# A state recurrence's B and C broadcast by TensorE in place of a DMA, its product with C moved to VectorE, and smaller moves between engines

### What is the reference?

```python
x = L0_attn_x                                  # (4, 512, 128)
xn = layernorm(x)
# layer 0, s: a recurrence of N = 16 states over the 512 tokens
xp = xn @ Wx.T; Bm, Cm = xp[..., :N], xp[..., N:2*N]; delta = softplus(xp[..., 2*N:])
def step(h, inp):
    dt, bt, ct, xt = inp
    h = exp(dt[:, None, :] * A[None, :, None]) * h + dt[:, None, :] * bt[:, :, None] * xt[:, None, :]
    y = einsum('bnh,bn->bh', h, ct) + D * xt
    return (h, y)
s = scan(step, ...) @ Wout.T
# layer 0, g: causal attention of 16 heads, then 8 experts (top 2 weighted), GELU
g = silu(block(xn)); x = x + s * g
# layer 1: attention with position bias and a gate, times silu of 8 experts
xn = layernorm(x)
x = x + attention1(xn) * silu(experts1(xn))
```

### Which lines change?

- B and C: the product is made in 96 rows (the 32 rows three times), and split into three bf16 parts (`bcS`) that sum to it. For each state a matmul with a 0/1 column broadcast over 128 output partitions picks and sums the three parts of one row, into bank 7: first B, then, in the same bank, C. The write to memory and the 16 loads are gone.
- The product with C is VectorE's, reading PSUM; GpSimd keeps the addition to y.
- u, h and decay buffers are 2, 3 and 3 (before: h and decay 4 each, u in the loaded buffer).
- The input is loaded, normed and turned in two halves.
- Copies of the middle part of q, the norm of the input for the recurrence and the norm after layer 0's attention go from VectorE to ScalarE; the last part of q is computed by VectorE for the first half and by GpSimd for the others.
- The causal mask of the first half's score units is a matmul that starts the accumulation, in place of GpSimd's select on the exponentials.
- Layer 0's first-half experts sum in one bank (6) in place of two; the router's bias is added by VectorE.
- All lists are reordered. Dummy matmuls: 31 in place of 49.

```diff
 SP
-        ... rest weights:0,6 bias:0 bcw bcl:0 bcl:2 bcl:1 bcl:3 ... bcl:12 bias:6 bcl:13 bias:7,1
-        bias:7,2 bias:7,3 bias:7,0 bcl:14 bcl:15 weights:1,0 ...
+        weights:0,0 weights:0,1 weights:0,4 weights:0,6 rest ... weights:0,7
+        bias:6 bias:7,1 bias:7,0 bias:7,2 bias:7,3 weights:1,0 ...
-                sync.dma_start(xcur[:], d["x"].rearrange("(a p) d -> p a d", p=P)).then_inc(x_loaded, 16)
+                def load_x(a):
+                    sync.dma_start(xcur[:, tiles(0, a), :], d["x"][half(a), :].rearrange("(a p) d -> p a d", p=P))\
+                        .then_inc(x_loaded[a], 16)
-                def rows_in(m):
-                    sync.wait_ge(bc_written, 16)
-                    if m >= BC_BUFS:
-                        sync.wait_ge(c_used, m - BC_BUFS + 1)
-                    row = bass.AP(tensor=scr_bc.tensor, offset=m * T, ap=[[0, P], [N * T, 2], [1, T]])
-                    sync.dma_start(bc_buf[:, m % BC_BUFS], row).then_inc(bc_loaded[m % BC_BUFS], 16)
 TensorE
-                    nc.tensor.matmul(ps[0:2 * N, BC_BANK, :], wbc[:, 0:2 * N], xnT[0][:], start=True, stop=True).then_inc(bcd_ps, 1)
+                    nc.tensor.matmul(ps[0:96, BC_BANK, :], wbc, xnT[0][:], start=True, stop=True).then_inc(bcd_ps, 1)
+                def state_b(m):
+                    if m == 0:
+                        pe.wait_ge(dt_ready, 1)
+                    else:
+                        pe.wait_ge(c_used, m)
+                    nc.tensor.matmul(ps[:, BC_BANK, :], bcast_sel[:, m:m + 1].to_broadcast([96, P]),
+                                     bcS[:], start=True, stop=True).then_inc(b_ps, 1)
+                def state_c(m):
+                    pe.wait_ge(b_used, m + 1)
+                    nc.tensor.matmul(ps[:, BC_BANK, :], bcast_sel[:, N + m:N + m + 1].to_broadcast([96, P]),
+                                     bcS[:], start=True, stop=True).then_inc(c_ps, 1)
+                    if a == 0:                     # unit_scores
+                        for j in (0, 1):
+                            o = ps[:, bank + j, :].rearrange("p (c t) -> p c t", t=P)[:, 0:3:2, :]
+                            nc.tensor.matmul(o, mask_q[:], ident_bf[:].unsqueeze(1).to_broadcast([P, HT, P]),
+                                             start=True, stop=False, skip_group_check=True)
 ScalarE
+                def norm():
+                    act.wait_ge(xn_scale, 1)
+                    for i in range(NT):
+                        ins = nc.scalar.activation(xn0[:, i, :], xcur[:, i, :], ACT.Identity, bias=shift0[:, i:i + 1],
+                                                   scale=rstd0[:, 0, i:i + 1])
+                    ins.then_inc(xn_ready, 1)
+                def attention_norm(a):
+                    act.wait_ge(rstd_ready[2 + a], 2)
+                    for i in range(HT * a, HT * (a + 1)):
+                        ins = nc.scalar.activation(flat_tok[:, i, :], a_tok[:, i, :], ACT.Identity, bias=shift[:, i:i + 1],
+                                                   scale=rstd[:, i:i + 1])
+                    ins.then_inc(h2_ready, 1)
+                def b_and_c(stage):
+                    if stage == 0:
+                        act.wait_ge(bcd_ps, 1)
+                        nc.scalar.copy(bcS[:], ps[0:96, BC_BANK, :]).then_inc(bc_head, 1)
+                    elif stage == 2:
+                        act.wait_ge(bc_read, 1)
+                        nc.scalar.copy(bcS[32:64, :], bcR[32:64, :]).then_inc(bc_mid, 1)
+                        nc.scalar.copy(bcS[64:96, :], bcR[64:96, :]).then_inc(bc_mid, 1)
+                    else:
+                        act.wait_ge(bc_rest, 1)
+                        nc.scalar.copy(bcS[64:96, :], bcR[64:96, :]).then_inc(bc_ready, 1)
 GpSimd
-                def state_c(m):
-                    pool.wait_ge(scanned, m + 1)
-                    h = h_buf[:, m % SB, :]
-                    nc.gpsimd.tensor_tensor(h, h, bc_buf[:, m % BC_BUFS, 1, :], ALU.mult).then_inc(c_used, 1)
 VectorE
                 def state_b(m):
-                    dve.wait_ge(bc_loaded[m % BC_BUFS], 16 * (m // BC_BUFS + 1))
+                    dve.wait_ge(b_ps, m + 1)
                     if m == 0:
                         dve.wait_ge(dtx_ready, 1)
-                    u = bc_buf[:, m % BC_BUFS, 0, :]
-                    nc.vector.tensor_tensor(u, u, dtx[:], ALU.mult).then_inc(b_used, 1)
+                        dve.wait_ge(bc_ready, 1)
+                    if m >= 2:
+                        dve.wait_ge(scanned, m - 1)
+                    nc.vector.tensor_tensor(u_buf[:, m % 2, :], dtx[:], ps[:, BC_BANK, :], ALU.mult)\
+                        .then_inc(b_used, 1)
+                def state_c(m):
+                    dve.wait_ge(scanned, m + 1)
+                    dve.wait_ge(c_ps, m + 1)
+                    nc.vector.tensor_tensor(h_buf[:, m % 3, :], h_buf[:, m % 3, :], ps[:, BC_BANK, :],
+                                            ALU.mult).then_inc(c_used, 1)
 TensorE's list, a part
+        mm2:0,0,26 mm2:0,0,27 turnh:1 stC:10 mm1:0,0,28 mm1:0,0,29 mm1:0,0,30 mm1:0,0,31 stB:11 route:0,1 mm1:0,1,0
+        stC:11 mm1:0,1,1 mm1:0,1,2 mm1:0,1,3 mm1:0,1,4 stB:12 mm2:0,0,28 mm2:0,0,29 mm2:0,0,30 stC:12 mm2:0,0,31
 VectorE's list, a part
+        bias:5,1 stB:10 scan:10 stC:10 add:0,0,6 stB:11 scan:11 stC:11 route:0,1 stB:12 scan:12 stC:12 add:0,0,7
```

More of the change, by code:

```diff
@@ L48 @@
[L48 to L52, removed]
@@ L78 @@
[L78 to L82, removed]
+        bvec fill:4 turnhh:0 fill:2 qk:0,0 projv:0,0 turnhh:1 fill:3 turnx:0 stack:0,0,0 stack:0,0,1 stack:0,0,2
@@ new lines @@
+        projv:0,1 stack:0,0,3 stack:0,0,4 fill:1 stack:0,0,5 fill:1 stack:0,0,6 fill:1 stack:0,0,7 bc max:0,0 fill:2
+        qk:0,1 max:0,1 delta max:0,2 max:0,3 fill:1 max:0,4 fill:1 max:0,5 fill:1 max:0,6 fill:1 max:0,7 fill:1
+        stack:0,1,0 stack:0,1,1 fill:1 stack:0,1,2 turn:0,0,0 stack:0,1,3 stack:0,1,4 stack:0,1,5 fill:1 turn:0,0,1
+        stack:0,1,6 stack:0,1,7 fill:1 turn:0,0,2 max:0,8 turn:0,0,3 unit:0,0 unit:0,1 fill:2 max:0,9 max:0,10
+        pv:0,0 max:0,11 stB:0 out:0,0,0 unit:0,2 fill:2 unit:0,3 unit:0,4 turn:0,1,0 stC:0 unit:0,5 pv:0,1 unit:0,6
@@ new lines @@
+        unit:0,7 pv:0,2 stB:1 unit:0,8 out:0,0,1 unit:0,9 pv:0,3 out:0,0,2 max:0,12 stC:1 max:0,13 out:0,0,3 pv:0,4
+        flatT:0,0 unit:0,10 fill:1 attout:0,0 unit:0,11 max:0,14 fill:2 max:0,15 fill:1 stB:2 max:0,16 pv:0,5
+        max:0,17 turnh:0 max:0,18 fill:1 out:0,1,0 mm1:0,0,0 mm1:0,0,1 max:0,19 route:0,0 stC:2 mm1:0,0,2 mm1:0,0,3
+        max:0,20 turn:0,1,1 mm1:0,0,4 mm1:0,0,5 mm2:0,0,0 mm2:0,0,1 turn:0,1,2 mm2:0,0,2 mm2:0,0,3 wT:0 stB:3 b2:0
+        unit:0,12 max:0,21 stC:3 mm2:0,0,4 mm2:0,0,5 unit:0,13 max:0,22 max:0,23 unit:0,14 pv:0,6 stB:4 mm1:0,0,6
@@ new lines @@
+        out:0,1,3 mm1:0,0,24 bias:5,0 stC:8 flatT:0,1 bias:5,1 mm1:0,0,25 mm1:0,0,26 stB:9 mm2:0,0,18 mm2:0,0,19
+        mm1:0,0,27 stC:9 attout:0,1 mm2:0,0,20 mm2:0,0,21 mm2:0,0,22 mm2:0,0,23 mm2:0,0,24 mm2:0,0,25 stB:10
+        mm2:0,0,26 mm2:0,0,27 turnh:1 stC:10 mm1:0,0,28 mm1:0,0,29 mm1:0,0,30 mm1:0,0,31 stB:11 route:0,1 mm1:0,1,0
+        stC:11 mm1:0,1,1 mm1:0,1,2 mm1:0,1,3 mm1:0,1,4 stB:12 mm2:0,0,28 mm2:0,0,29 mm2:0,0,30 stC:12 mm2:0,0,31
+        mm1:0,1,5 mm1:0,1,6 mm1:0,1,7 stB:13 mm1:0,1,8 mm2:0,1,0 mm2:0,1,1 stC:13 mm2:0,1,2 mm2:0,1,3 mm1:0,1,9
@@ L83 @@
+        attout:1,1
     """,
     "ACT": """
[L85 to L88, removed]
@@ new lines @@
+        osb:0,0,2 unit:0,8 unit:0,9 osb:0,0,3 flatT:0,0 unit:0,10 unit:0,11 dA:2 dA:3 attnorm:0 osb:0,1,0 turnh:0
+        mm1:0,0,0 mm1:0,0,1 mm1:0,0,2 mm1:0,0,3 rexp:0,0 mm1:0,0,4 mm1:0,0,5 wT:0 unit:0,12 dA:4 unit:0,13 dA:5 dA:6
+        unit:0,14 mm1:0,0,6 mm1:0,0,7 mm1:0,0,8 mm1:0,0,9 mm1:0,0,10 mm1:0,0,11 mm1:0,0,12 mm1:0,0,13 mm1:0,0,14
+        mm1:0,0,15 mm1:0,0,16 mm1:0,0,17 dA:7 unit:0,15 unit:0,16 unit:0,17 unit:0,18 osb:0,1,1 unit:0,19 dA:8
+        unit:0,20 unit:0,21 bias:1 dA:9 osb:0,1,2 unit:0,22 unit:0,23 bias:3 mm1:0,0,18 mm1:0,0,19 osb:0,1,3
@@ L106 @@
+        stack:1,1,1 stack:1,1,2 stack:1,1,3 stack:1,1,4 stack:1,1,5 stack:1,1,6 stack:1,1,7 mm1:1,1,7 osb:1,0,3
+        exp1:8 exp1:9 tp:8 exp1:10 exp1:11 tp:10 exp1:12 osb:1,1,0 exp1:13 exp1:14 tp:12 exp1:15 osb:1,1,1 tp:14
+        osb:1,1,2 osb:1,1,3 upd:1,1
     """,
     "POOL": """
-        consts norm residual ystart klast:0,0 pads klast:0,1 bias:1 bias:11 unit:0,0 unit:0,1 unit:0,2 unit:0,3
-        unit:0,4 unit:0,5 unit:0,6 unit:0,7 bias:13 unit:0,10 unit:0,11 attout:0,0 cmul:0 stC:0 cmul:1 cmul:2
@@ L113 @@
+        unit:0,23 stC:7 stC:8 attout:0,1 stC:9 stC:10 stC:11 stC:12 stC:13 stC:14 stC:15 norm1:0 q2:1,0 klast:1,0
+        norm1:1 klast:1,1 q2:1,1
     """,
     "DVE": """
[L115 to L117 removed]
@@ L118 @@
-        turn:0,1,0 max:0,12 max:0,13 out:0,0,2 out:0,0,3 max:0,14 bias:2 attout:0,0 bc:0 max:0,15 attnorm:0
```

(113 more changed lines are left out.)

281 lines of the change are left out of this document (141 added, 140 removed).

### Where does the old version spend its time?

One profiled execution on the slowest core, in us unless ns is written; L12 is line 12 of the kernel. 1 busy time (PEld: TensorE's weight loads), 2 busy tenths in 40 slices (PEclk: granted clock), 3 DMA queues, 4 the chain that ended last, 5 costly groups with the idle time before them and its releaser, 6 DMA issues.

```text
span 254.1 us, 4988 instructions; the slowest of 8 cores (239.9 to 254.1 us)
## 1 busy us (share of the span) xinstructions
PE 209.8 (83%) x1777; PEld 156.4 (62%) x1777; DVE 167.0 (66%) x420; ACT 155.4 (61%) x282; POOL 82.4 (32%) x100
## 2 busy tenths in 40 slices
PE   0799799999998497767898930499999999999794
PEld 0465353444674254647786820499987899888584
DVE  5471667879999893899976008156448773348954
ACT  5327164677996485773875810046776796767772
POOL 4340346622029599679753004510101001000000
PEclk9999999999997769998999985579999999999999
DMA  6999200002905965986999983035262000000000
GB/s 110 206 296 238 81 30 3 1 3 35 227 0 82 127 85 138 117 115 68 148 106 220 254 274 102 0 77 173 84 170 82 0 4 4 0 0 3 3 10 13
DMA packets 13018, 23.42 MB, mean 92 GB/s; under 512 B 1282, under 2 KB 2186, under 8 KB 12994
## 3 DMA queue, kind: packets, MB, share of 16 engines
q1 hardware_dynamic: 12994, 23.10, 43.5%
HBM read 22.86 MB, written 0.24 MB: 91 GB/s over the span
## 4 chain that ended last, share of the span: by engine, by line
PE 40%; issue 20%; POOL 19%; SPq 7%; DVE 6%; DMA 5%; ACT 1%; POOLq 0%; DVEq 0%
PE ps L854 12%; POOL ssm L1166 8%; POOL ssm L1158 7%; PE ps L829 6%; PE ps L741 4%; SPq L549 4%; PE ps L659 3%; DMA stack_mem<-scr_bc 3%; PE ps L764 3%; DMA odd_core<-in_odd_core 3%; POOL probs_all L1134 2%; SPq L548 2%; PE ps L662 2%; DVE ssm L1336 2%; PE ps L825 2%
## 5 line engine op out<-in xcount | busy, mean ns | idle before, releaser
L854 PE MATMUL ps<-w2s,mid 128*128 128x128 f32 x384 | 55.9, 290 | 1.8 <-DVE acc L1486 1.8
L854 PEld LDWEIGHTS ps<-w2s,mid 128*128 128x128 f32 x384 | 50.3, 201 | 6.0 <-issue 3.8
L1158 POOL TENSOR_TENSOR ssm<-ssm,stack_mem 128x512 f32<-128x512 f32 x16 | 22.2, 1390 | 46.0 <-DVE ssm L1429 46.0
L1018 ACT ACTIVATE mid<-ps,rest 128x256 f32<-128x256 f32 x64 | 27.8, 473 | 10.1 <-PE ps L854 5.7
L1422 DVE TENSOR_TENSOR stack_mem<-stack_mem,xnT 128x512 f32<-128x512 f32 x16 | 16.9, 1063 | 23.6 <-DMA stack_mem<-scr_bc 23.6
L825 PE MATMUL ps<-h2T,w1s 128*128 128x256 f32 x128 | 31.9, 392 | 0.0
L1329 DVE TENSOR_REDUCE maxq<-ps 128x2 f32<-128x256 f32 (+3 forms) x32 | 24.8, 817 | 7.8 <-PE ps L701 7.7
L825 PEld LDWEIGHTS ps<-h2T,w1s 128*128 128x128 f32 x128 | 23.6, 195 | 4.0 <-issue 0.9
L1166 POOL TENSOR_TENSOR ssm<-ssm 128x512 f32<-128x512 f32 x16 | 25.3, 1582 | 1.1
L962 ACT ACTIVATE probs_all<-ps 128x768 f32<-128x768 f32 (+1 forms) x24 | 20.2, 877 | 5.3 <-PE ps L729 5.3
L1429 DVE TENSOR_TENSOR_SCAN ssm<-ssm,stack_mem 128x512 f32<-128x512 f32 x16 | 23.3, 1460 | 0.2
(11 more groups left out here) (213 smaller groups left out, 346.1 us busy)
## 6 DMA issues: line engine op xcount, KB each, us to landing
stack_mem<-scr_bc SPq DMA_DIRECT2D x16, 512.0 KB, 8.3
w1s<-in_w SPq DMA_DIRECT2D x16, 256.0 KB, 5.8
w2s<-in_w SPq DMA_DIRECT2D x16, 256.0 KB, 7.0
bias_kT<-scr SPq DMA_DIRECT2D x4, 1024.0 KB, 17.8
rest<-in_rest SPq DMA_DIRECT2D x1, 472.0 KB
front<-in_front SPq DMA_DIRECT2D x1, 309.0 KB, 4.6
bias_kT<-in_pos_biasT SPq DMA_DIRECT2D x1, 289.0 KB
xcur<-in_x SPq DMA_DIRECT2D x1, 256.0 KB, 3.5
```

Of the source, the lines that this page charges most:

```text
L854: ins = nc.tensor.matmul(ps[:, out_bank(l, a, e), tile(i)], mid[:, m + P * i:m + P * (i + 1)], w2s[:, e, ft, :], start=(ft == 0 and i == 0 ...
L1018: nc.scalar.activation(mid[:, m:m + HW], ps[:, bank, 0:HW], ACT.Gelu, bias=b1c[:, n:n + 1], scale=1.0).then_inc(mid_ready[0], 1)
L1158: nc.gpsimd.tensor_tensor(h, h, bc_buf[:, m % BC_BUFS, 1, :], ALU.mult).then_inc(c_used, 1)
```

### What were the times without the change?

| | before |
|---|---|
| time, median of 3 runs (lowest to highest) | 255.98 us (255.12 to 257.7) |
| profiled execution: its time, its span | 255.92 us, 254.1 us |
| busy: TensorE, VectorE, ScalarE, GpSimd | 209.8, 167.0, 155.4, 82.4 us |
| B and C row loads | 16 of 512.0 KB, 8.3 us to landing (median) |
| bias loads | 4 of 1024.0 KB, 17.8 us to landing (median) |
| spans of the 8 cores | 239.9 to 254.1 us |

### What happened to the run time?

New time over old: 0.9409, so faster.

| | before | after |
|---|---|---|
| time, median of 4 runs each (lowest to highest) | 256.74 us (255.12 to 257.7) | 241.23 us (240.54 to 242.64) |
| ratio of the two, with its 95% interval | | 0.9409 [0.9337, 0.9481] |
| profiled execution: span of the slowest core | 254.1 us | 238.8 us |
| busy: TensorE, VectorE, ScalarE, GpSimd | 209.8, 167.0, 155.4, 82.4 us | 214.1, 162.1, 167.0, 50.8 us |
| bytes moved by the core's DMA queues | 23.42 MB | 14.97 MB |

The change makes the kernel 15.5 us faster. The slowest core is core 7 before and core 2 after, and the rows are theirs.

What follows compares the result with a forecast made beforehand. Loads of B and C rows bound layer 0's recurrence; VectorE's sum, -23.6 + 12 - 5 - 3 + 8 = -12 us, plus 1 to 2 us more gain, mostly bounded by TensorE's 14.2 us gap, gave about -13: 242 us, 235 to 251.

Steps and rivals of the forecast that it cites:

- The main cause: Layer 0's recurrence: loads of broadcast rows of B and C hold the kernel; VectorE waits 23.6 us for them.
- the sum: VectorE to the recurrence's last state: -23.6 + 12 - 5 - 3 + 8 = -12 us.
- 12 us of products with C more: Recurrence: 16 products added on VectorE, reading PSUM, cost 12 us.
- The 3 us for work that leaves VectorE: Up to the recurrence's last state: two norms, about 3 us, and copies leave VectorE for ScalarE.
- The trips between the two engines: Recurrence, B and C sharing one bank: exposed trip of about 0.6 us for next B, 16 times, 10 us, partly filled.
- The halved start: Start of layer 0: with second products moved ahead of the projection, about 1 to 2 us more gain.
- the moved second products: Second products moved ahead of the projection: with the halved start, about 1 to 2 us more gain.
- 743 ns from another operation: Recurrence: price taken for each 512-column VectorE product with an operand in PSUM.
- The product with B fell from 1063 ns, as forecast: Recurrence: VectorE's products with B fall from 1063 ns to near 743 ns, 5 us less.
- some 10 us for 32 matmuls: TensorE in the recurrence: 32 added matmuls of 512 bf16 columns at 409 ns, some 10 us, with idle time there.
- dropping 18: TensorE: 18 fills of the same 512-column shape dropped, 7 us less.
- about 92 us with little change: All of layer 1, after the projection of the recurrence's result: about 92 us of the span, little changed.

### Why the time came out as forecast, and which steps did not

The measured time, 241.23 us, lies by the forecast of 242. The main cause was named rightly, but the sum met the time partly by luck, because errors cancel.

**The main cause.** The kernel is faster because the recurrence no longer waits for loaded rows of B and C. Before, VectorE waited 23.6 us for them, 14.7 us of it for one row issued behind four 1024 KB bias loads in the same queue, and TensorE then stood 14.2 us with layer 1 still to do. The kernel before with the row loads after the third state left out, and nothing else changed, took 242.18 us, a ratio of 0.9437 (interval 0.9097 to 0.9777) against 0.9409 for the whole change. The cores of the kernel before say the same: the two that waited least for rows, 6.0 and 8.0 us, also had short spans, 240.9 and 239.9 us, where the slowest core took 254.1 us. Moving only the bias loads behind the rows brought the last addition forward by nearly 14 us (to 147.1 us from 160.9), but the next layer's weights then came late, TensorE stood 6.2 us ahead of the matmuls that use them, and the time was 248.66 us, ratio 0.9759. With the broadcast by TensorE 8.45 MB less go through the queues, the last addition begins at 148.1 us, and TensorE does not stand for those weights.

**The sum was laid on the wrong engine.** The prediction added up VectorE's work: 23.6 us of waits less, 12 us of products with C more. After the change TensorE sets the pace. It is busy for 39.66 of the last 41.1 us before the projection, and with VectorE's product with C cut from 512 to 8 columns the kernel took 242.17 us, ratio 0.9461, no less than the changed kernel's 0.9409. What I counted as a cost of 12 us was nearly free. The 3 us for work that leaves VectorE was too small, too: its busy time fell by 4.9 us (167.0 to 162.1) although the product with C added 10.9, and the product with B and the scan together fell by only 7.9, so the rest of its work fell by some 8 us.

**The trips between the two engines were mis-sized.** B and C share one PSUM bank, and I took 10 us, of which 8 went into the sum, for matmuls that VectorE must wait for. It waited 2.4 us for B and 0.2 us for C.

**The halved start was to give 1 to 2 us with the moved second products, and the start came later instead.** The first score unit began at 51.5 us on the slowest core, 38.5 us before. GpSimd's new order puts two bias steps, whose input lands at 31.3 us, ahead of the last parts of keys and queries, and TensorE waited 8.4 us. After that wait it worked for 16.6 us at a granted clock of 0.50. The prediction did not look at what GpSimd's first steps wait for. With those parts put ahead of the bias steps the kernel took 233.04 us, ratio 0.9188: the change gives 6 to 8 us back there. Core 1 had no such wait and a granted clock of 1.00 in those stretches, and its span was 227.0 us against 238.8.

**These misses cancel.** Costs on VectorE that were hardly paid made the sum too cautious, and the late start, which it did not have, took the surplus away. Between the first score unit and the end of the last addition to y lie 123.7 us before (38.5 to 162.2) and 97.9 us after (51.5 to 149.4), 26 us less. Of that 13 us are eaten by the later start. What was left, 13 us, happened to be what the forecast's sum gave. That is luck.

**The prices.** For a 512-column product reading PSUM I took 743 ns from another operation; measured were 683 ns with B and 682 with C, 10.9 us each. The product with B fell from 1063 ns, as forecast, but not because reading PSUM is cheaper: before, with two inputs in SBUF, its fastest execution took 656 ns and its slowest 1764; after, all 16 lie between 669 and 690 ns. What fell away are the slow executions. For the fetches I wrote some 10 us for 32 matmuls, though 32 x 409 ns is 13.1; measured were 12.3 us. The 31 dummy matmuls left took 12.7 us, so dropping 18 saved 4.1 us and not 7, as the mean of one rose from 409 to 469 ns.

**What follows the last addition.** The prediction took about 92 us with little change. From the end of the last addition to the end of the span it was 91.9 us before (162.2 to 254.1) and 89.4 after (149.4 to 238.8). Between 162.2 and 170.0 us of the kernel before, right after the standstill, the granted clock was 0.63 on the mean of its two levels, and a projection matmul took 438 ns; after, 275 ns at 1.00. From the last addition's end to the transposed input of layer 1, the kernel before took 9.9 us and the one with no row load after the third, with the same lists, 8.1: about 2 us of the gain are the clock, which the prediction had left out. The changed kernel took 8.3 us there. So the second products moved ahead of the projection show no gain in this stretch: the projection began at 151.2 us, 1.8 us after the last addition had ended, while TensorE was still busy with them.

**What stays open.** With the early wait mended, the changed kernel has a ratio of 0.9188 against the 0.9437 that taking away the loads gave. That is some 6 us for the other parts of the change, but the interval of the second, 0.9097 to 0.9777, holds the first, so it is not certain. Whether it comes from the earlier start of the recurrence (first scan at 59.8 us, 73.5 before), from GpSimd's relief (50.8 us busy, 82.4 before), or from the mask and norms, was not separated. The kernel before with only the product with C on VectorE took 254.98 us against 258.87, too scattered to tell, and its wait of 15.7 us for the late row stayed. Leaving out the row loads takes away both the waits for them and their traffic beside the other loads; the runs do not tell the two apart.

### What carries over to other kernels?

When a wait falls on a DMA, look first at what else stands ahead in its queue: a load of 16 KB was waited for 11.4 us where one of 512 KB was waited for 14.7 us, and reordering passed 6 of some 14 us to the loads behind. Before adding a moved operation to an engine's sum, ask which engine will bound the stretch once the wait is gone. When lists are reordered, read the head of every engine's list against the landing times of the loads, also that of the least busy engine: one step waiting on a late load cost 6 to 8 us of the whole kernel. When TensorE is the engine that stands, look also at its granted clock behind the wait: here it was 0.50 for another 16.6 us.

### What did the runs show of the hardware that I had not expected?

- A load of B and C rows with 16 of 512 columns (16 KB), issued behind four loads of 1024 KB, was waited for 11.4 us; with full rows it was 14.7 us.
- VectorE's product with two SBUF inputs took 656 to 1764 ns beside a busy GpSimd, with one SBUF and one PSUM input 669 to 690 ns. The Trainium skill, page "GPSIMD Engine Reference", section "1. Specifications", names contention between GpSimd and VectorE instructions with two SBUF inputs. The two ranges agree with it, but GpSimd's load fell at the same time, so they do not prove it. The scan, which keeps two SBUF inputs, took 3029 ns once after the change, with a median of 1224; GpSimd was at work in nearly all of that time (from 105.50 and from 107.58 us, the scan from 105.56).
- A matmul that sums three of 96 rows and spreads the sum over 128 partitions and 512 columns took 385 ns; two of them replace a load that took 8.3 us to land.
- A standstill of TensorE of 14.3 us was followed by 7.8 us at a mean granted clock of 0.63. One of 8.4 us was followed by 16.6 us at 0.50, with TensorE busy for 16.31 of them.
